# The last 32 tokens of an expert layer with their four experts side by side in the partitions

### What is the reference?

```
x = x + conv_attn(group_norm(x))       # 16 heads over 7x7 tokens of an image
t = x as tokens                        # (256, 49, 256)
t = t + attn(layer_norm(t))            # causal, one head
xf = layer_norm(t)
s = xf @ gate_W + gate_b               # 4 experts
w = softmax over the 2 largest of s, 0 for the others
def expert(e):
    h = relu(LN(xf @ W1[e] + b1[e]) * g1[e] + be1[e])
    return LN(h @ W2[e] + b2[e]) * g2[e] + be2[e]
out = t + xf + sum over e of w[e] * expert(e)
```

### Which lines change?

In block 4 the four experts of the 32 tokens take the four quarters of the 128 partitions. The tokens are loaded four times, one copy for each quarter. h1 is one product of 256 columns for all four experts, 16 matmuls in float32, each with 32 tokens as weights and written to its expert's quarter. The norm, the turn (2 pieces instead of 8) and z (4 matmuls for the bias and 8 for the product) follow in the same form. combine uses for each row the weight of its own expert (own_sum) and g2_rows. One matmul with fold_of adds the four quarters, on top of the weighted be2, and finish adds the result to acc; block 4 has no gather and no acc_start. Three small masks are made in the setup by VectorE (tail_masks), and g2_rows is loaded with w2. SCHEDULE is a new list throughout: block 4's operations are fewer, and those of the setup and of the other blocks stand in another order. The diff leaves out declarations and the lists of names, and most of SCHEDULE.

```diff
--- before.py
+++ after.py
@@ -62,6 +62,7 @@
 TAIL = TOKENS - (D_BLOCKS - 1) * DT
 TAIL_TILES = -(-TAIL // P)
+assert TAIL * E4 == P
 FIRST_IT = -LAG["A"]
 
 
@@ -84,6 +85,9 @@
     def block(self, stage):
         return self.it + LAG[stage]
+
+    def packed(self, stage="D"):
+        return self.block(stage) == D_BLOCKS - 1
 
     def tiles(self, stage="D"):
         return TAIL_TILES if self.block(stage) == D_BLOCKS - 1 else TT
@@ -124,115 +128,114 @@
 SCHEDULE = """
-load_xf:0:0 load_xf:0:1 load_w:0:0 load_w:0:1 masks:0:0 zero_e2:0:0 gn_square:0:0 gn_sums:0:0 load_w:0:7
-group_mean:0:0 load_w:0:2 gn_stat:0:0 gn_moments:0:0 load_w:0:3 gn_square:0:1 gn_sums:0:1 gn_rstd:0:0 load_xt:0:0
...
-z:3:5 z_sq:3:4 z_rstd:3:3 combine:3:3 z_rstd:3:4 gather:3:3 turn_h:4:6 z:4:0 z_sq:3:5 combine:3:4 h_out:4:4 z_rstd:3:5
-h_out:4:5 h_out:4:6 gather:3:4 turn_h:4:7 be2_sum:4:0 z:4:1 h_out:4:7 combine:3:5 z_sq:4:0 gather:3:5 acc_start:4:0
-z_rstd:4:0 z_sq:4:1 store_out:3:0 combine:4:0 z_rstd:4:1 gather:4:0 combine:4:1 gather:4:1 store_out:4:0
+load_xf:0:0 load_xf:0:1 load_w:0:0 load_w:0:1 masks:0:0 gn_square:0:0 gn_sums:0:0 load_w:0:7 zero_e2:0:0
+group_mean:0:0 load_w:0:2 gn_stat:0:0 zero_prob:0:0 gn_square:0:1 gn_sums:0:1 gn_moments:0:0 gn_stat:0:1
+gn_moments:0:1 gn_rstd:0:0 gn_center:0:0 q_bias:0:0 gn_rstd:0:1 gn_scale:0:0 k_bias:0:0 qkv:0:0 gn_center:0:1 qkv:0:1
...
+combine:2:4 g_out:3:0 h1_rstd:3:5 turn_xf:4:0 turn_xf:4:1 z:3:0 z_sq:2:5 xf_hi:4:0 z_rstd:2:5 xf_hi:4:1 xf_lo:4:0
+h1_scale:3:5 xf_lo:4:1 gather:2:4 h1:4:0 z_sq:3:0 combine:2:5 z_rstd:3:0 gather:2:5 be2_sum:3:0 h1_sq:4:0 turn_h:3:4
+acc_start:3:0 turn_h:3:5 h_out:3:4 z:3:1 h1_rstd:4:0 combine:3:0 h_out:3:5 store_out:2:0 h1_scale:4:0 gather:3:0
+gate:4:0 z_sq:3:1 turn_h:3:6 gate_copy:4:0 turn_h:3:7 be2_sum:3:1 h_out:3:6 z:3:2 z_rstd:3:1 h_out:3:7 combine:3:1
+gate_exp:4:0 gather:3:1 acc_start:3:1 z:3:3 z_sq:3:2 gate_weights:4:0 z_rstd:3:2 z:3:4 z_sq:3:3 combine:3:2 z_rstd:3:3
+z:3:5 gather:3:2 z_sq:3:4 combine:3:3 z_rstd:3:4 turn_h:4:0 turn_h:4:1 gather:3:3 turn_g:4:0 z_sq:3:5 z:4:0
+combine:3:4 h_out:4:0 z_rstd:3:5 h_out:4:1 gather:3:4 combine:3:5 g_out:4:0 gather:3:5 store_out:3:0 fold:4:0 z_sq:4:0
+z_rstd:4:0 base:4:0 combine:4:0 finish:4:0 store_out:4:0
@@ -328,6 +331,13 @@
         g2 = sb("g2", [P, E4, C])
         be2 = sb("be2", [STACK, C], F32R)
+        g2_rows = sb("g2_rows", [P, C])
+        expert_of = sb("expert_of", [P, E4])
+        same_token = sb("same_token", [P, TAIL])
+        fold_of = sb("fold_of", [P, E4, TAIL])
+        xe_f = sb("xe_f", [P, CC, TAIL])
+        own_w = sb("own_w", [P, E4])
+        own_sum = sb("own_sum", [P, 1])
         xf = sb("xf", [P, CC, BT])
@@ -631,7 +645,8 @@
             (e2_loaded, [(raw_b2[row:row + 1, :], ins["b2"].rearrange("e n -> (e n)").unsqueeze(0)) for row in (0, B2_LO)] +
              [(raw_be2[row:row + E4, :], ins["be2"]) for row in range(0, STACK, 32)] + [(g2[:, :, :], ins["g2"].partition_broadcast(P))]),
-            (w2_loaded, [(w2[:, :, :], ins["w2"].rearrange("e (c p) n -> p (e c) n", p=P))]),
+            (w2_loaded, [(w2[:, :, :], ins["w2"].rearrange("e (c p) n -> p (e c) n", p=P))] +
+             [(g2_rows[TAIL * e:TAIL * (e + 1), :], ins["g2"][e, :].partition_broadcast(TAIL)) for e in range(E4)]),
             (v_w_loaded, [(wqkv[:, :, 2 * C:3 * C], ins["wqkv_t"].rearrange("(c p) n -> p c n", p=P)[:, :, 2 * C:3 * C])]),
         ]
         LOADED = {loaded: 16 * len(parts) for loaded, parts in LOADS}
@@ -711,7 +726,11 @@
                     if acc_ready.due(s, 1, 1):
                         sp.wait_ge(acc_ready.sem, acc_ready.at(s, 1, 1))
-                    sp.dma_start(to, of).then_inc(t2_loaded.sem, 16)
+                    if s.packed():
+                        for e in range(E4):
+                            sp.dma_start(t2_in[TAIL * e:TAIL * (e + 1), 0, :], of).then_inc(t2_loaded.sem, 16)
+                    else:
+                        sp.dma_start(to, of).then_inc(t2_loaded.sem, 16)
 
                 def store_t2(s, _):
 
@@ -722,7 +741,7 @@
 
                     to, of = by_tile(out, s, "F", acc[:, s.par])
-                    sp.wait_ge(combined.sem, combined.at(s, 4 * s.tiles("F"), 1))
+                    sp.wait_ge(combined.sem, combined.at(s, 1 if s.packed("F") else 4 * s.tiles("F"), 1))
                     if out_stored.due(s, 1, 1):
                         sp.wait_ge(out_stored.sem, out_stored.at(s, 1, 1))
                     sp.dma_start(to, of).then_inc(out_stored.sem, 16)
@@ -990,6 +1009,15 @@
                     if s.block("D") == 0:
                         pe.wait_ge(w1_split.sem, w1_split.at(SETUP, CC))
+                    if s.packed():
+                        for c in range(CC):
+                            for w in (w1_hi, w1_lo):
+                                for e in range(E4):
+                                    mm = pe.matmul(to[TAIL * e:TAIL * (e + 1), 0:C], xe_f[:, c, :],
+                                                   w[:, c, e * C:(e + 1) * C].bitcast(F32),
+                                                   start=(c == 0 and w is w1_hi), stop=(c == CC - 1 and w is w1_lo))
+                        mm.then_inc(h1_ready.sem, 1)
+                        return
                     tok, cols = slice(t * P, (t + 1) * P), slice(half * 2 * C, (half + 1) * 2 * C)
                     split_product(to, lambda c: xe_h[:, c, tok], lambda c: xe_l[:, c, tok],
                                   lambda c: w1_hi[:, c, cols], lambda c: w1_lo[:, c, cols]).then_inc(h1_ready.sem, 1)
@@ -1015,7 +1043,10 @@
 
                     to = take(s, "turn_h", k)
-                    pe.wait_ge(h1_scaled.sem, h1_scaled.at(s, s.tiles("E") * (k // HC + 1), 1))
+                    if s.packed("E"):
+                        pe.wait_ge(h1_scaled.sem, h1_scaled.at(s, 1, 1))
+                    else:
+                        pe.wait_ge(h1_scaled.sem, h1_scaled.at(s, s.tiles("E") * (k // HC + 1), 1))
                     for t in range(s.tiles("E")):
                         mm = pe.transpose(to[:, t * P:(t + 1) * P], h_tok[:, t, k * P:(k + 1) * P], ident[:, :])
                     mm.then_inc(h_turned.sem, 1)
@@ -1024,6 +1055,17 @@
                     half, t = divmod(i, s.tiles("E"))
                     to = take(s, "z", i)
+                    if s.packed("E"):
+                        for e in range(E4):
+                            pe.matmul(to[TAIL * e:TAIL * (e + 1), 0:C], ones_rows[:, 0:TAIL].bitcast(F32), b2_rows[:, e * C:(e + 1) * C].bitcast(F32),
+                                      start=True, stop=False)
+                        pe.wait_ge(h_relued.sem, h_relued.at(s, CC))
+                        for c in range(CC):
+                            for e in range(E4):
+                                mm = pe.matmul(to[TAIL * e:TAIL * (e + 1), 0:C], h[:, e * CC + c, 0:TAIL], w2[:, e * CC + c, :],
+                                               start=False, stop=(c == CC - 1))
+                        mm.then_inc(z_ready.sem, 1)
+                        return
                     if s.block("E") == 0:
                         pe.wait_ge(w2_centered.sem, w2_centered.at(SETUP, E4))
                         pe.wait_ge(b2_split.sem, b2_split.at(SETUP, 1))
@@ -1038,7 +1080,16 @@
                     mm.then_inc(z_ready.sem, 1)
 
+                def fold(s, _):
+
+                    to = take(s, "fold")
+                    pe.wait_ge(g_t_ready.sem, g_t_ready.at(s, 1, 1))
+                    pe.matmul(to[:, 0:C], g_t[:, 0:P], be2[:, :], start=True, stop=False)
+                    pe.wait_ge(tail_masks_ready.sem, tail_masks_ready.at(SETUP, 3))
+                    pe.wait_ge(tmp_ready.sem, tmp_ready.at(s, 1))
+                    pe.matmul(to[:, 0:C], fold_of[:, :, :].rearrange("p e t -> p (e t)"), tmp[:, 0, :], start=False, stop=True).then_inc(folded, 1)
+
 
 
@@ -1258,6 +1309,8 @@
                     if gate_ready.due(s, 1, 1):
                         act.wait_ge(gate_ready.sem, gate_ready.at(s, 1, 1))
+                    if s.packed():
+                        act.activation(xe_f[:, c, :], bank(s, "turn_xf", c)[:, 0:TAIL], ACT.Copy, bias=1.0)
                     act.activation(xe_h[:, c, 0:w], bank(s, "turn_xf", c)[:, 0:w], ACT.Copy,
                                    bias=1.0).then_inc(xe_h_ready.sem, 1)
 
@@ -1277,6 +1330,10 @@
                         act.wait_ge(zeroed, ZEROED["root_eps"])
 
+                    if s.packed():
+                        act.activation(h1_sq_out[:, 0, :], bank(s, "h1", i)[:, 0:C], ACT.Square, bias=root_eps[:, 0:1],
+                                       scale=C ** -0.5, accum_out=h1_ss[:, i, 0:1]).then_inc(h1_squared.sem, 1)
+                        return
                     for e in range(2):
                         last = act.activation(h1_sq_out[:, e, :], bank(s, "h1", i)[:, e * C:(e + 1) * C], ACT.Square,
```

(101 more changed lines are left out.)

136 lines of the change are left out of this document (57 added, 79 removed).

### What does the profiler show before the change?

The page is one execution under the profiler, slowest core; times in us unless marked ns, Lnnn a source line. Parts: engine busy times, 40 slices in busy tenths (PEclk is TensorE's granted clock), DMA queues, the critical chain, the costliest instruction groups (busy, mean ns, idle before and its releaser), DMA issues. The chain is left out here.

```text
span 294.6 us, 6791 instructions; the slowest of 8 cores (290.8 to 294.6 us)
## 1 busy us (share of the span) xinstructions
PE 258.6 (88%) x2256; PEld 212.6 (72%) x2256; DVE 207.0 (70%) x510; ACT 208.4 (71%) x551; POOL 192.4 (65%) x206
## 2 busy tenths in 40 slices
PE   1869858698889996799997999999999999999990
PEld 1746756475667774777995997898888888868770
DVE  4726999999999999956799677372184475547253
ACT  3463825686676399289896487888987689797861
POOL 6721878496656879567666444443746788685786
PEclk9998959999999999699999899999999999999997
DMA  6999101012000301000010301200011201001001
GB/s 155 193 283 259 51 5 54 0 22 90 0 2 12 101 3 55 2 1 2 3 55 2 108 3 41 71 0 2 0 58 49 60 2 53 6 0 57 0 1 59
DMA packets 12542, 14.15 MB, mean 48 GB/s; under 512 B 1674, under 2 KB 11640, under 8 KB 12508
## 3 DMA queue, kind: packets, MB, share of 16 engines
q1 hardware_dynamic: 12508, 13.72, 17.0%
HBM read 10.51 MB, written 3.21 MB: 47 GB/s over the span
## 5 line engine op out<-in xcount | busy, mean ns | idle before, releaser
L1037 PE MATMUL ring_ps<-w,h 128*128 128x256 f32 x208 | 49.3, 380 | 0.2 <-ACT h L1309 0.2
L1938 POOL TENSOR_TENSOR acc<-acc,tmp 128x256 f32<-128x256 f32 x52 | 37.9, 729 | 13.4 <-issue 4.9
L1037 PEld LDWEIGHTS ring_ps<-w,h 128*128 128x128 f32 x208 | 39.3, 190 | 5.9 <-ACT h L1309 0.7
L1880 POOL TENSOR_TENSOR prob<-prob,rden 128x784 f32<-128x784 f32 x16 | 24.4, 1534 | 20.8 <-DVE rden L1558 20.8
L1873 POOL TENSOR_TENSOR logit<-logit,lmax 128x784 f32<-128x784 f32 x16 | 24.9, 1564 | 14.5 <-DVE lmax L1549 14.2
L1323 ACT ACTIVATE z_sq_out<-ring_ps,root_eps 128x256 bf16<-128x256 f32 x52 | 24.1, 472 | 8.7 <-PE ring_ps L1037 8.5
L1785 POOL TENSOR_TENSOR h_r<-h_ss,minus_half 128x2 f32<-128x2 f32 x26 | 18.0, 698 | 16.9 <-ACT h_sq_out L1281 16.9
L1281 ACT ACTIVATE h_sq_out<-ring_ps,root_eps 128x256 bf16<-128x256 f32 x52 | 24.4, 483 | 6.2 <-PE ring_ps L752 5.6
L823 PE MATMUL ring_ps<-xn,wqkv 128*128 128x392 f32 (+2 forms) x80 | 26.1, 482 | 2.7 <-DVE xn L1528 2.5
L1309 ACT ACTIVATE h<-ring_ps,be,g 128x384 f32<-128x384 f32 (+1 forms) x40 | 23.8, 634 | 5.4 <-PE ring_ps L1020 3.0
L1785 POOL TENSOR_TENSOR z_r<-z_ss,minus_half 128x2 f32<-128x2 f32 x26 | 18.1, 700 | 12.5 <-ACT z_sq_out L1323 12.3
(11 more groups left out here) (186 smaller groups left out, 737.1 us busy)
## 6 DMA issues: line engine op xcount, KB each, us to landing
xb<-in_x_tok SPq DMA_DIRECT2D x4, 392.0 KB
t_scratch<-t SPq DMA_DIRECT2D x4, 392.0 KB
t_in<-t_scratch SPq DMA_DIRECT2D x4, 384.0 KB, 3.2
out<-acc SPq DMA_DIRECT2D x4, 384.0 KB, 2.5
xf<-in_x_feat SPq DMA_DIRECT2D x3, 392.0 KB, 3.4
h_tok<-in_w SPq DMA_DIRECT2D x1, 1024.0 KB, 9.8
w<-in_w SPq DMA_DIRECT2D x1, 1024.0 KB, 11.6
wqkv<-in_wqkv_t SPq DMA_DIRECT2D x1, 512.0 KB, 5.3
```

What stands on the lines that cost most here:

```text
L1037: mm = pe.matmul(to[:, e * C:(e + 1) * C], h[:, row, tok], w2[:, row, :], start=False, stop=(e == 1 and c == CC - 1))
L1880: pool.tensor_tensor(prob[:, p % 2, :, 0:N], prob[:, p % 2, :, 0:N], rden[:, p % 2, :].unsqueeze(2).to_broadcast([P, HEADS, N]), ALU.mult) ...
L1938: pool.tensor_tensor(mine, mine, tmp[:, n % SLOTS, :], ALU.add).then_inc(combined.sem, 1)
```

### How fast was the old version?

| | |
|---|---|
| measured time, median of 3 | 296.05 us (295.62 to 297.75) |
| profiled execution | 296.29 us, span of its slowest core 294.6 us |
| span of the eight cores | 290.8 to 294.6 us |
| TensorE busy | 258.6 us (88%) |
| ScalarE busy | 208.4 us (71%) |
| VectorE busy | 207.0 us (70%) |
| GpSimd busy | 192.4 us (65%) |

### What happened to the run time?

The kernel now needs 6.4% less time.

The kernel takes 277.63 us (median of 4, 276.67 to 277.70), before 296.09 us (295.62 to 297.75); the ratio is 0.936 (0.9318 to 0.9401). The profiled execution has a span of 274.5 us on its slowest core, before 294.6.

What follows compares the result with a forecast made beforehand. TensorE was taken to bound the kernel before the end, then GpSimd and a chain of small steps. Savings of 2.2 and 1.8 us gave 292.0; with start perhaps losing 1 and middle giving 1.5, 291.5 us, range 288.3 to 295.2.

Steps and rivals of the forecast that it cites:

- the account of the last block: Block 4: 2.2 us less ahead of block 3's last z and 1.8 us less after its last add, together 4.0 us.
- the size given to the new order of the other operations: Order outside the last block, called the uncertain part: start may be 1 us later, middle may give back about 1.5 us.
- the middle may give back about 1.5 us: Between start and last block: the newly drawn-up order may save about 1.5 us.
- the start may lose 1: Setup: the 1.80 us memset of prob on GpSimd, now before the first group-norm root, may delay the start by 1 us.
- TensorE sets the pace and is nearly full from 200 us on: Before the end of the old kernel: TensorE is the limit, busy 258.6 of 294.6 us, nearly full from 200 to 285 us.
- The strongest way to the other side: Slower case: start loses 1 us, reordered middle makes VectorE waits worth 5 us, tail gives only 2: 300 us.
- z: Block 4: two products of about 2.4 us become one with four overlapping column groups, taken as 1.3 us.
- h1: Block 4: two halves of about 1.75 us become sixteen full-precision products in four groups, estimated at 1.8 us.
- the stretch from block 3's last add to the end: Tail: root, weight and scaling, fold, finish and store, with gaps, need 5.0 us instead of 6.8.
- the fold: Tail, between weight and scaling and finish: 0.7 us; its full precision was called a small cost.

### Why was the prediction wrong?

The forecast was 291.5 us (288.3 to 295.2); measured were 277.63. The direction and the account of the last block were right. The step that failed is the size given to the new order of the other operations.

- **The main cause is the new order of all engines, not the packing.** With the order alone (block 4 unpacked, its end laid out by hand) the kernel took 285.15 us, a ratio of 0.956, or 13 of the 18.5 us; with the packing alone 294.29 us on its chip, a ratio of 0.9885, or 3.4 us. The two miss the whole by 2 us. The hand-made end of the first of them can account for that: it reaches the load of block 4's tokens at 234.2 us, as early as the new kernel (235.0; before 249.9), and then needs 4.1 us more than the kernel before. What the packing and the order do for each other in the last 40 us was not taken apart further.
- **The step that the middle may give back about 1.5 us and the start may lose 1** was the one that failed: 0.5 us net for a reordering that gave 15.0 before block 4 began. The 1.5 us was a guess with no row behind it, although the granted clock of the page before had slices of 8, 5, 6 and 8 tenths ahead of 170 us, and the waits of 3.7, 2.3, 2.2 and 1.95 us were to be read in its trace. That the forecast named the right direction for the middle was not worked out from anything. TensorE idled 17.9 us between 20 and 170 us and had a mean clock of 0.93; after, 10.8 us and 1.00. The start did lose what was said: the first qkv at 10.56 us against 9.72 on that core.
- **That TensorE sets the pace and is nearly full from 200 us on** was right there, but the time was lost earlier, where the busy share hides two things: waits, and work done at 1.2 GHz, which counts as busy.
- **The waits.** Nine VectorE operations of the kernel before were held beside a GpSimd operation, 18 us above their shortest times together; the new order leaves six, 8 us together, and with the order alone VectorE was busy for 200.5 us instead of 207.0. On the slowest core held operations stood ahead of four of TensorE's long waits, those that end at 41, 54, 119 and 160 us. One wait was tested by itself. A VectorE subtraction of 8 columns whose two operands both lie in SBUF was held for 4.67 us, as long as two GpSimd operations in a row; TensorE then waited 3.7 us. Moved to a place where GpSimd is idle, it took 0.15 us and the kernel 293.02 us, a ratio of 0.986, 4.1 us for one operation. By the Trainium skill, page "SBUF — State Buffer", section "SBUF: two separate sides", a VectorE operation with two inputs in SBUF and a GpSimd operation that reads SBUF exclude each other for a whole instruction. The trace agrees, 0.15 against 4.67 us, and here the hold went on over both of two GpSimd operations in a row; an add with one input in PSUM ran its usual 0.96 us beside the same GpSimd operations.
- **The clock.** Behind that wait (3.3 idle of 4 us) TensorE worked full at a granted clock of 0.50. With small products run inside three of the old kernel's waits the clock stayed at 1.00 near 120 us, though the gate's product started as long after GpSimd's operation as before, and the kernel took 293.26 us, a ratio of 0.9885: 3.4 us, though not all falls were taken away. All of it was won behind that product; the falls of the clock near 40 us were gone as well, and up to the product that had brought 0.1 us in the median of the cores. So one fall cost time and another none; that this hangs on whether the rest waits for TensorE at that place is argued, not shown. The new order has waits of at most 1.6 us between 20 and 250 us. Five of its eight cores show no fall before the last 15 us, the other three one near 40 us, and they are not slower (spans of 273.5 to 274.3 us, the others 272.9 to 274.5). The Trainium skill, page "TensorE: Matmul & The Clock Gate", Part 1, says that the share of the clock's pulses that reaches the array is set by how busy the array has lately been. The traces agree at the gate, 0.50 behind the 3.3 idle us.
- **The strongest way to the other side**, 300 us through new waits on VectorE, did not come: VectorE is as full from 30 to 110 us as before (76.6 of 80 us, before 77.4), but fewer waits of TensorE hang on it.
- **The last block** was forecast at 4.0 us: packing alone gave 3.4 (2.4 to 4.4). Its parts: z 1.71 us against 1.3; h1 1.9 against 1.8; the stretch from block 3's last add to the end 5.4 against 5.0, where the fold alone took 1.19 us instead of 0.7, at a granted clock of 0.50. Four column groups do overlap: sixteen records of 256 columns in z took 1.07 us, where eight records of the full width take 1.89.

Until the load of block 4's tokens TensorE of the slowest core is idle for 7.4 us less and busy for 7.6 us less with nearly the same number of records (222.2 and 214.6 us); the two make up the 15.0. That adds up what TensorE did, it does not price each cause: a wait and the fall behind it come together, and a fall near 40 us cost nothing. Two of the causes were tested by themselves, the held operation at the gate (4.1 us, the clock behind it included) and the clock (3.4 us), and the new order of the first 56 us as a whole (5.3 us). These overlap and do not add up to the order's 13 us; the other waits one by one were not tried.

### What carries over to other kernels?

When a change comes with a new order of everything, price the order from the rows too: add up TensorE's waits and (1 - mean clock) of each stretch of the kernel before; here that was 17.9 us and up to 10.5 us, and it was the pool from which the gain came. It bounds the gain and does not forecast it. A small VectorE operation that takes far longer than others of its kind is held: list them, look at what GpSimd does at that time, and move the one that is free to move to where GpSimd is idle, not merely earlier. Moving the held one four VectorE operations earlier changed nothing (ratio 1.0035, 0.9995 to 1.0075), since GpSimd was busy there too. A wait of a few us can cost TensorE twice, where the clock falls behind it; whether it costs the kernel anything has to be tried place by place.

### What did the runs show of the hardware that was not expected?

- A held VectorE operation is not let in between GpSimd's operations: it waited 4.67 us for two in a row of 2.3 each, and 5.37 us when it came during a third one ahead of them.
- Not only operations with two inputs in SBUF were held: a copy of 128x196 took 2.89 us beside two memsets (0.26 in the new order of the first 56 us), and a tensor_scalar of 64x4 took 3.22 us beside two subtractions on GpSimd (0.16).
- Filling three waits with useless products made the kernel 1.15% faster. With the products issued behind two of the waits instead of inside them it was 0.8% slower.
- Not every wait is followed by a fall: in the kernel with the one operation moved, a wait of 2.4 us near 155 us was followed by none on five of eight cores, and by 3.4 us at the lower clock on the other three.
